# Column sums of the mask in 32-column quarters one tile sooner, degrees kept as rows, and one row-sum product moved to TensorE

### What does this kernel compute?

```python
h = relu(layernorm(x))
deg = adj.sum(axis=1, keepdims=True)
x = x + concat([h, adj @ h / (deg + 1)], -1) @ W.T
h = relu(layernorm(x))
support = h @ weight
mask = (adj != 0)
rank = cumsum(mask, axis=1)
k = minimum(rank[:, -1:], 100)
pos = rank - (rank[:, -1:] - k)
w = mask * where(pos > 0, 0.5 ** (k - pos), 0)
out = x + w @ support + bias
```

### What does the change do?

The column counts of a tile are made in four products of 256 nodes and 32 columns, in place of two of 512 nodes and 64 columns; a strip's 64 tiles are counted in two segments of 32, and `carry` and `not_first` take the counts over the seam. `before` has 256 elements a partition in place of 512, and goes back in four DMAs in place of two. In stored groups (but the first of a strip) `totals` stands behind tile 1 in place of tile 2. The degrees of strips 0 to 6 are made as rows by two products, copied by ScalarE, and turned into columns by DMAs. In odd groups that are stored (not in the last strip, and after group 3), TensorE adds the row sums of the last tile (`sums`), and VectorE those of the other three. The `end_*` steps stand a few tiles later, and two groups of strip 3 are stored that were direct. The scheme of the first rows (`first_rows`, `support_v`) follows the quarters.

```diff
+SEG = 32
...
...
-DIRECT_GROUPS = (0, 2, 4, 6, 6, 8, 10, 12)
+DIRECT_GROUPS = (0, 2, 4, 4, 6, 8, 10, 12)
...
+    def totals_at(n):
+        if n < 3:
+            return 3 if n < 2 else 2
+        return 2 if is_direct(n) or n % groups == 0 else 1
+    def pe_summed(n):
+        return PE_SUMS < n < total - groups and n % 2 == 1 and not is_direct(n)
...
+        quads = [slice(q * SEG, (q + 1) * SEG) for q in range(4)]
+        nodes = [slice(q * QUAD, (q + 1) * QUAD) for q in range(4)]
+        segments = GROUP * groups // SEG
+        seg_groups = SEG // GROUP
+        assert segments == 2
...
+            seg = n % groups // seg_groups
+            return slice(seg * QUAD, (seg + 1) * QUAD)
         temps_at = (0, 8, 16, 0, 16)
...
-                for c in range(2):
-                    row = F * c + n % groups * GROUP
-                    sp.dma_start(mask[0:1, n % RING, :, chunks[c]], before[row:row + GROUP, n % RING, :]
+                first = n % seg_groups * GROUP
+                for q in range(4):
+                    row = SEG * q + first
+                    sp.dma_start(mask[0:1, n % RING, :, nodes[q]], before[row:row + GROUP, n % RING, :]
                                  ).then_inc(before_in[n % RING], 16)
...
+                    for q in range(4):
+                        at = SEG * q + row % SEG
+                        pool.dma_start(support_v[at:at + TILES // 2, row // SEG, q % 2, :], rows).then_inc(support_v_in, 16)
+            def degree_columns(e):
+                pool.wait_ge(deg_copied, e + 1)
+                for t in range(TILES):
...
+                    for q in range(4):
+                        nc.tensor.matmul(tot_ps[quads[q], counted(n)], carry[:, q, :], before[:, (n - 1) % RING, :],
+                                         start=False, stop=True, skip_group_check=True)
                 for k in range(GROUP):
-                    tau = n % groups * GROUP + k
+                    tau = n % seg_groups * GROUP + k
                     matrix = later_z if k == OWN_TILE else later
-                    for c in range(2):
-                        ins = nc.tensor.matmul(tot_ps[halves[c], :], matrix[:, tiles - 1 - tau:2 * tiles - 1 - tau],
-                                               mask[:, n % RING, k, chunks[c]], start=tau == 0, stop=True,
+                    for q in range(4):
+                        ins = nc.tensor.matmul(tot_ps[quads[q], counted(n)], matrix[:, SEG - 1 - tau:2 * SEG - 1 - tau],
+                                               mask[:, n % RING, k, nodes[q]], start=n % groups == 0 and k == 0, stop=True,
                                                skip_group_check=True)
+                if n % groups == seg_groups - 1:
+                    for q in range(4):
+                        ins = nc.tensor.matmul(tot_ps[quads[q], counted(n + 1)], not_first[:],
+                                               mask[:, n % RING, GROUP - 1, nodes[q]], start=True, stop=True, skip_group_check=True)
                 ins.then_inc(totals_done, 1)
             def rank(n, k, c):
                 if k == 0 and c == 0:
-                    pe.wait_ge(before_in[n % RING], 32 * (n // RING + 1))
+                    pe.wait_ge(before_in[n % RING], 64 * (n // RING + 1))
                 if last_in_bank(n, k, c):
                     pe.wait_ge(relu_done, relus(*last_in_bank(n, k, c)))
...
-                if k == 0:
+                if n < PE_SUMS and k == 0:
                     pe.wait_ge(adj_in[n % SLOTS], 16)
...
                 for c in range(2):
                     cols = slice(k * STRIP + c * CHUNK, k * STRIP + (c + 1) * CHUNK)
-                    ins = nc.tensor.matmul(e1_ps[halves[c], :], ones[:], adj[:, n % SLOTS, cols], start=n == 0 and k == 0,
+                    ins = nc.tensor.matmul(e1_ps[halves[c], :], ones[:], adj[:, n % SLOTS, cols], start=opening,
                                            stop=True, skip_group_check=True)
-                if k == GROUP - 1:
+                if n < PE_SUMS and k == GROUP - 1:
                     ins.then_inc(pe_sums_done, 1)
...
-                    pe.wait_ge(res_ready, e)
-                else:
-                    pe.wait_ge(pe_sums_ready, 1)
-                for t in range(TILES):
-                    col = deg_ps[:, place(t):place(t) + 1]
-                    ins = nc.tensor.matmul(col, deg_part[:, t * P:(t + 1) * P], ones[:, 0:1],
-                                           start=True, stop=True, skip_group_check=True)
-                    if e == 0:
-                        ins = nc.tensor.matmul(col, pe_sums[:, in_half(t)], half_ones[:, t // 4:t // 4 + 1],
-                                               start=False, stop=True, skip_group_check=True)
+                if e == strips - 1:
+                    pe.wait_ge(deg_copied, e)
+                    for t in range(TILES):
+                        ins = nc.tensor.matmul(deg_ps[:, place(t):place(t) + 1], deg_part[:, t * P:(t + 1) * P], ones[:, 0:1],
+                                               start=True, stop=True, skip_group_check=True)
+                    ins.then_inc(deg_done, 1)
+                    return
+                for c in range(2):
+                    ins = nc.tensor.matmul(e1_ps[halves[c], :], ones[:], deg_part[:, chunks[c]], start=False, stop=True,
+                                           skip_group_check=True)
                 ins.then_inc(deg_done, 1)
             def end_agg(e):
                 pe.wait_ge(neigh_ready, e + 1)
-                pe.wait_ge(r_ready, e + 1)
+                pe.wait_ge(lin_added, e + 1)
                 for t in range(TILES // 2):
-                    ins = nc.tensor.matmul(e1_ps[:, in_half(t)], neigh_t[:, in_half(t)],
+                    ins = nc.tensor.matmul(e0_ps[:, in_half(t)], neigh_t[:, in_half(t)],
                                            w2[:].rearrange("p a f -> p (a f)"), start=True, stop=True)
                 ins.then_inc(agg_done, 1)
...
-                pair_products(e1_ps, wn).then_inc(sup_done, 1)
+                pair_products(e0_ps, wn).then_inc(sup_done, 1)
             def end_own(e):
+                pe.wait_ge(res_ready, e + 1)
...
             early_at = {(12, 1): [end_ht], (13, 1): [end_linear], (15, 2): [end_degree]}
             pe.wait_ge(fills, 2)
...
                             direct(t)
                     if n + 1 < total:
+                        if pe_summed(n + 1) and k == GROUP - 1:
+                            sums(n + 1, k)
                         l0(n + 1, k)
                     if not opens:
                         rank(n, k, 1)
-                    if k == totals_at and n + 2 < total:
+                    if k == totals_at(n) and n + 2 < total:
                         totals(n + 2)
                     if not opens:
                         for t in waiting:
...
                     pe.wait_ge(w_v_ready, s + 1)
-                    for c in range(2):
-                        ins = nc.tensor.matmul(o_ps[s % 2][c], support_v[:, c, :], w_v[:, s, :].bitcast(BF16), start=False,
-                                               stop=True, skip_group_check=True)
...
-                if n % groups == 2 and n >= groups:
-                    act.wait_ge(rank_v_ready, n // groups)
-                nc.scalar.activation(before[:, n % RING, :], tot_ps[:], ACT.Identity, bias=before_bias[:, 0:1]
+                if n % seg_groups == 2 and n >= seg_groups:
+                    act.wait_ge(rank_v_ready, n // seg_groups)
+                nc.scalar.activation(before[:, n % RING, :], tot_ps[:, counted(n)], ACT.Identity, bias=before_bias[:, 0:1]
                                      ).then_inc(before_ready, 1)
...
             def support_hi(e):
                 act.wait_ge(sup_done, e + 1)
-                nc.scalar.activation(support[:, own(e), 0:F], e1_ps[:].rearrange("p (t f) -> p t f", f=F), ACT.Copy
+                nc.scalar.activation(support[:, own(e), 0:F], e0_ps[:].rearrange("p (t f) -> p t f", f=F), ACT.Copy
                                      ).then_inc(hi_done, 1)
...
-            end_at = {(3, 0): [rank_v_copy], (6, 0): [x1_std], (7, 1): [h1t_copy],
-                      (8, 0): [support_hi], (8, 3): [own_copy], (9, 1): [support_lo]}
-            early_at = {(12, 3): [ht_copy]}
+            end_at = {(3, 0): [rank_v_copy], (7, 0): [x1_std], (8, 1): [h1t_copy],
+                      (9, 0): [support_hi], (10, 1): [support_lo], (10, 3): [own_copy]}
+            early_at = {(12, 3): [ht_copy], (15, 2): [degree_copy]}
             squares_at = {(0, 3): 3, (1, 3): 4}
             x_std_at = {(1, 1): 3, (2, 1): 4}
...
                         store(n - 1)
-                    if (k, 1) == fetch_at and n + 2 < total:
+                    if k == totals_at(n) and n + 2 < total:
                         fetch_before(n + 2)
                     if s == 0 and (n, k) in squares_at:
...
                     nc.vector.tensor_copy(deg_acc[:], adj[:, n % SLOTS, :]).then_inc(deg_added, 1)
```

(146 more changed lines are left out.)

11 lines of the change are left out of this document (3 added, 8 removed).

### What does the profiler show before the change?

How to read it: one execution, slowest core, us unless ns; L and a number is a source line. 1 busy time by engine, 2 the same in 40 slices (tenths; PEclk the granted TensorE clock), 3 DMA queues, 4 the chain that set the end, 5 groups by cost and what they waited for, 6 DMA issues and landing times.

```text
span 1142.8 us, 18069 instructions
## 1 busy us (share of the span) xinstructions
PE 1106.4 (97%) x7057; PEld 462.2 (40%) x7057; DVE 985.8 (86%) x582; ACT 903.6 (79%) x1196; POOL 69.1 (6%) x96
## 2 busy tenths in 40 slices
PE   6899999999999999999999999999999999999997
PEld 2333433343334333443344344434443444444443
DVE  6899799989998998799888987898789878788785
ACT  3888688878887888788887887787878787797761
POOL 4000000100010001000100000000000000120000
PEclk9999999999999999999999999999999999999999
DMA  9899899989997999789968986797769772988871
GB/s 370 298 400 424 356 343 399 392 340 372 398 386 269 368 391 351 278 322 395 378 243 314 410 319 241 287 400 281 259 245 381 289 253 92 398 288 302 296 264 60
DMA packets 48675, 367.25 MB, mean 321 GB/s; under 512 B 7344, under 2 KB 8464, under 8 KB 32208
## 3 DMA queue, kind: packets, MB, share of 16 engines
q10 hardware_dynamic: 30096, 307.77, 70.1%
q1 hardware_dynamic: 14288, 47.98, 11.5%
q0 software_dynamic: 4208, 10.36, 2.5%
HBM read 317.82 MB, written 47.19 MB: 319 GB/s over the span
## 4 chain that ended last, share of the span: by engine, by line
PE 66%; DVE 20%; ACT 5%; DMA 5%; issue 3%; ACTq 1%; DVEq 0%
PE l L483 23%; DVE deg_acc L1037 11%; PE rank L467 10%; PE tot L452 6%; PE part L510 6%; PE rank L668 6%; DVE mask L1023 5%; PE part L668 5%; DMA codes<-code 4%; PE part L467 2%; ACT code L761 2%; PE e L531 2%; PE e L556 1%; ACT w_direct L756 1%; PE e L525 1%
## 5 line engine op out<-in xcount | busy, mean ns | idle before, releaser
L483 PE MATMUL l<-adj,h_all 128*64 128x512 f32 x2048 | 527.8, 596 | 11.5 <-DVE h_all L982 10.2
L1037 DVE TENSOR_TENSOR deg_acc<-deg_acc,adj 128x4096 f32<-128x4096 f32 x117 | 517.0, 4418 | 0.0
L1023 DVE TENSOR_SCALAR mask<-adj 128x3072 bf16<-128x3072 f32 x128 | 224.9, 1757 | 90.5 <-PE rank L467 71.0
L756 ACT ACTIVATE w_direct<-rank 128x512 int16<-128x512 f32 x288 | 168.3, 600 | 69.9 <-PE rank L467 65.7
L467 PE MATMUL rank<-mask,here 128*64 128x512 bf16 x928 | 179.1, 386 | 8.9 <-ACT w_direct L756 4.9
L761 ACT ACTIVATE code<-part 128x1024 uint8<-128x1024 f32 x152 | 155.2, 1021 | 36.9 <-PE part L467 35.4
L483 PEld LDWEIGHTS l<-adj,h_all 128*64 128x64 f32 x2048 | 144.5, 138 | 83.8 <-issue 21.1
L713 ACT ACTIVATE mask<-adj 128x512 bf16<-128x512 f32 (+1 forms) x181 | 145.6, 805 | 2.2 <-DMA adj<-adj_t 2.2
L467 PE MATMUL part<-mask,here 128*64 128x512 bf16 x608 | 118.2, 386 | 1.0 <-ACT code L761 0.7
L467 PEld LDWEIGHTS rank<-mask,here 128*64 128x64 bf16 x928 | 51.9, 109 | 156.0 <-ACT code L761 52.8
L510 PE MATMUL part<-w_direct,support 128*64 128x512 bf16 x768 | 114.9, 379 | 0.0
(11 more groups left out here) (169 smaller groups left out, 836.4 us busy)
## 6 DMA issues: line engine op xcount, KB each, us to landing
adj<-adj_t ACTq DMA_DIRECT2D x126, 2048.0 KB, 10.4
codes<-code ACTq DMA_DIRECT2D x80, 512.0 KB, 11.7
adj<-codes SPq DMA_DIRECT2D x45, 512.0 KB, 5.2
mask<-codes SPq DMA_DIRECT2D x17, 512.0 KB, 5.5
code<-codes SPq DMA_DIRECT2D x9, 512.0 KB, 5.4
deg_acc<-codes SPq DMA_DIRECT2D x9, 512.0 KB, 4.5
adj<-adj_t SPq DMA_DIRECT2D x2, 2048.0 KB, 11.3
mask<-before SPq DMA_DIRECT2D x256, 4.0 KB
```

The lines of the kernel that those rows point to most:

```text
L483: ins = nc.tensor.matmul(l0_ps[halves[c], :], h_all[:, place(tau), :], adj[:, n % SLOTS, cols], start=tau == 0, stop=True, skip_group_chec ...
L756: nc.scalar.activation(w_direct[:, k % 2, cols].bitcast(I16), rank_ps[:, cols], ACT.Relu, bias=bias, scale=CODE_UNIT).then_inc(relu_done, 1)
L1023: nc.vector.tensor_scalar(mask[:, n % RING, OWN_TILE + 1:, :].rearrange("p k i -> p (k i)"), adj[:, n % SLOTS, (OWN_TILE + 1) * STRIP:], 0 ...
L1037: nc.vector.tensor_tensor(deg_acc[:], deg_acc[:], adj[:, n % SLOTS, :], ALU.add).then_inc(deg_added, 1)
```

### How long did it take before?

| | |
|---|---|
| time, median of 3 | 1146.81 us (1144.51 to 1147.84) |
| profiled execution | 1144.9 us, span 1142.8 us |
| TensorE busy | 1106.4 us (97%), 7057 matmuls |
| VectorE busy | 985.8 us (86%) |
| ScalarE busy | 903.6 us (79%) |
| granted TensorE clock | 0.996 |
| HBM traffic | 319 GB/s over the span |
| chain that ended last | PE 66%, DVE 20%, ACT 5%, DMA 5% |
| totals, `tot` L452 | 1024 products, 153.3 us busy |
| row sums, `deg_acc` L1037 | 117 additions, 517.0 us busy |

### What was expected?

VectorE was taken to pace stored groups before the change and TensorE direct ones; with TensorE's stored loop at 7.0 us, 1147 + 28 - 7 - 7 = 1161 us, less some us at strip starts: 1158 us, range 1112 to 1184.

### Did it help?

The edit cost 5.6% of the run time.

The changed kernel takes 1210.37 us (1210.07 to 1212.72, three runs) against 1146.81 us (1144.51 to 1147.84): 63.6 us more, a ratio of 1.0564 with a 95% interval of 1.0532 to 1.0596. The profiled execution took 1212.72 us, with a span of 1210.8 us and a granted clock of 0.993.

A forecast was written before the change was run, and what follows sets the result against it.

The forecast's parts named there:

- The main cause: In stored groups TensorE's moved column sums wait for ScalarE's own-tile mask: a stall of about 1 us in every one.
- the term for the stored groups: TensorE's loop in stored groups takes 7.0 us against 6.6, over about 70 groups: +28 us.
- The cut from 7.2 to 7.0 us: TensorE's average stored-group loop of 7.2 us was taken as 7.0, some of it falling into existing waits.
- The loop of a plain group: TensorE in a stored group without its own row sums: 6.0 - 0.2 + 1.0 = 6.8 us.
- The row sums on TensorE: TensorE gets 0.86 us more in each of some 37 groups; VectorE is relieved of 1.1 us in each.
- The gain of the 32-column sums: Totals in 46 direct groups fall from 0.86 to 0.43 us, at most 20 us; 7 us counted after switching costs.
- The degree block: The 1.88 us block making the degrees shrinks to about 0.9 us, seven times: 7 us gained.

### Why was the prediction right in direction and wrong in size?

The forecast was 1158 us, in a range of 1112 to 1184 us, slower with a chance of 0.55; 1210.37 us were measured.

**The main cause was named before the run, and it is shown.** In stored groups the column sums of group n+2 were moved from behind tile 2 to behind tile 1. They need the own tile's mask, which ScalarE makes only after it has copied the ranks of group n's own tile (1.11 us for the copy and 1.05 us for the mask), and TensorE has only 1.3 us of work between those ranks and the new place. The prediction named this wait and took it at about 1 us; the trace of the changed kernel shows 1.12 us. The kernel before with this move alone took 1211.23 against 1146.59 us, 64.6 us more. The changed kernel with the sums back behind tile 2 took 1158.29 us. With the sums left behind tile 1 and ScalarE's two steps exchanged, so that the mask is there sooner, it took 1149.92 us. The idle time in front of the column sums was 62.9 us in the changed kernel, 0.7 us before, and 8.1 us after the exchange.

**The step that failed is the term for the stored groups, +28 us.** The prediction added the stall to TensorE's work, came to a loop of 6.8 us, and 7.6 us with the row sums, 7.2 us on average, then took 7.0 us because "some of it falls into waits that exist", and set that against 6.6 us in about 70 groups: 0.4 us each. Measured from mask to mask, the stored groups took 7.54 us on average against 6.68, 0.86 us more each, or about 60 us in 70 groups. Three things make up the difference:

- The cut from 7.2 to 7.0 us had nothing behind it. TensorE had no waits to spare in these groups: with the move alone a plain stored group measured 7.27 us, which is 6.02 us of work, 1.15 us of stall and 0.10 us at the start of the group, all in a row.
- The loop of a plain group was put a little short: 6.9 to 7.1 us were measured for 6.8, and 7.8 to 8.0 for 7.6.
- The small products of a strip's end were left out. In the kernel before they fitted beside VectorE's work, and a group with them took 6.01 or 6.60 us. Once TensorE's loop is the longest they come on top: with the move alone the same groups took 8.00 and 9.11 us.

The main loop of the changed kernel as a whole, its gains taken off, is 54.9 us longer by its last mask (1008.30 against 953.36 us). The direction came out for the reason that was given, and not by luck; the chance put on it was only 0.55.

**The row sums on TensorE** were priced at 0.86 us in 37 groups, 32 us. Taking them back, with the column sums still behind tile 1, gave 25.0 us (1210.37 to 1185.41). With the column sums behind tile 2, it gave nothing by the medians (1158.29 and 1158.36 us). The price hangs on whether TensorE's loop is the longest.

**The gain of the 32-column sums** was counted as 7 us. In stored groups the block fell from 0.86 to 0.55 us, and in a direct group from 0.87 to 0.65 us, about 0.10 us of it a gap before the block: the rank pair before it is through at 742.54 + 0.22 = 742.76, the sums run from 742.86, and the next product starts at 743.41. The Trainium skill, on the page TensorEngine Tiling (Array Packing), Key Properties, says that a change of tiling mode drains TensorE; the trace agrees as far as there is a gap of 0.10 us before the block where the 64-column sums had none. But plain direct groups did not get shorter: one of strip 5 has its own-tile ranks at 737.76 and the next at 745.59, 7.83 us, against 7.75 before. Only those that carry small products too gained 0.2 us (8.46 to 8.27 and 8.96 to 8.77 us). The rows of the changed kernel in the plain one (timeline):

```profile
740.26 0.65 ACT L767 ACTIVATE mask<-adj 128x512 bf16<-128x512 f32 x1
...
740.77 0.60 PE L559 MATMUL part<-w_direct,support 128*64 128x512 bf16 x4
740.78 1.77 ACT L810 ACTIVATE w_direct<-rank 128x512 int16<-128x512 f32 x3
741.45 0.11 PEld L513 LDWEIGHTS rank<-mask,here 128*64 128x64 bf16 x2 [0.56 <-ACT w_direct L810]
```

TensorE would be through at 741.20 and starts at 741.45, after ScalarE's copy: what the sums save, ScalarE's chain of copies takes back. That is read from one kind of group and not tested by a run, and no run has the 32-column sums alone.

**The degree block** was counted as 7 us, from 1.88 to about 0.9 us in each of seven strips. The two products that replace it, four records in the trace, run from 523.79 to 524.65 at the end of strip 3, 0.86 us. So the block gave about 1.0 us seven times, as forecast. The group that holds it went from 7.66 to 6.14 us there and the next one from 8.10 to 8.76 us; other small steps moved in both, and no run separates them.

**A term was missing: the end phase.** The prediction had nothing for what follows the last mask, and it takes 202.5 us in place of 189.4. The runs of the changed kernel with one or more edits all have 200.6 to 200.8 us there, and the kernel before with the earlier place alone 191.1; so the 11 to 13 us belong to the rest of the change. One part is plain in the trace of the changed kernel:

```profile
1072.34 1.03 PE L734 MATMUL rank<-w_v,support_v 64*128 64x256 bf16 x8 [4.22 <-DMA support_v<-support]
```

The products of the first rows wait 4.2 us for the `support_v` transfers, of which there are now eight a strip in place of four; the kernel before has no such wait there. Their block takes 1.03 us where two products took 0.59 us (busy). Two more stored groups cost, by an estimate, some 1.8 us each (8 products of 128 columns at 0.22 us). That makes about 8 of the 13.1 us; none of it was run by itself, and the cause of the rest is open.

### What carries over to other kernels?

Before a step is moved ahead in an engine's program, follow the engine that makes its operands: here the new place was 1.3 us behind the point where ScalarE could start a chain of 2.2 us, so the stall was certain, and it came back in each of 72 groups. When a stall makes an engine's loop the longest, count all of it, with the handing over, and take nothing off for waits unless rows show them in those very groups. Then look again at the small steps that this engine did for nothing while another set the pace: they now cost their full time. If the operands can be made sooner by exchanging two steps of the other engine, that is a small edit: it brought 60.5 us here.

### What was not expected of the hardware?

The profile gave a wait for ScalarE's mask as "issue", 59.0 of the 62.9 us before the column sums; only the run in which ScalarE makes that mask before it copies the ranks, which brought the idle time down to 8.1 us, showed whose wait it was. Splitting a small transfer also has a price in its own queue: SyncE's issue of one takes 0.573 us (median), so four for `before` take about 2.3 us where two take about 1.1. In the changed kernel with the column sums behind tile 2 and all later row sums on VectorE, TensorE waited 32.8 us in all for `before`, against 0.2 us in the kernel before with its two transfers; how much of that is the splitting was not tested.
